# Order of the weight splits in the first two units, and another queue for the second layer's weights

**Trace summary.** The page is one execution under the profiler, slowest core; times in us unless marked ns, Lnnn a source line. Parts: engine busy times, 40 slices in busy tenths (PEclk is TensorE's granted clock), DMA queues, the critical chain, the costliest instruction groups (busy, mean ns, idle before and its releaser), DMA issues.

```text
span 2322.6 us, 53682 instructions
## 1 busy us (share of the span) xinstructions
PE 2274.9 (98%) x21674; PEld 1811.0 (78%) x21674; DVE 1779.5 (77%) x3373; ACT 927.2 (40%) x1754; POOL 917.4 (40%) x983
## 2 busy tenths in 40 slices
PE   6899999999999999999989999999999999999998
PEld 6678777788777788777877778877778877778875
DVE  8878888778787788787657677787777777777777
ACT  6344444444444443443423434333333333343332
POOL 3343443443444434434424334344344343343320
PEclk9999999999999999999999999999999999999999
DMA  7334454444445445445685454544554445545531
GB/s 225 82 83 119 116 118 116 114 122 123 102 117 131 105 123 132 102 111 127 185 232 120 105 120 120 130 119 111 117 123 117 130 106 112 130 109 129 130 96 62
DMA packets 493352, 282.91 MB, mean 122 GB/s; under 512 B 413744, under 2 KB 442288, under 8 KB 492080
## 3 DMA queue, kind: packets, MB, share of 16 engines
q1 hardware_dynamic: 493104, 279.48, 48.6%
HBM read 117.57 MB, written 62.72 MB: 78 GB/s over the span
## 4 chain that ended last, share of the span: by engine, by line
PE 92%; DVE 5%; DMA 1%; ACT 1%; issue 1%; POOL 0%; SPq 0%; DVEq 0%; ACTq 0%
PE ps_a L1661 10%; PE ps_a L1659 10%; PE ps_a L1663 10%; PE ps_a L1673 5%; PE ps_a L1677 5%; PE ps_a L1675 5%; PE ps_b L1661 5%; PE ps_b L1659 5%; PE ps_b L1663 5%; PE ps_b L1675 3%; PE ps_b L1673 3%; PE ps_b L1677 3%; PE ps_d L1661 2%; PE ps_d L1659 2%; PE ps_d L1663 2%; PE ps_s L1876 2%
## 5 line engine op out<-in xcount | busy, mean ns | idle before, releaser
L665 POOL TENSOR_TENSOR ring<-xr,ring 128x384 f16<-128x384 f32 x496 | 482.9, 987 | 738.3 <-ACT ring L815 738.3
L1659 PE MATMUL ps_a<-hop,w_hi 128*128 128x256 f16 x2232 | 609.5, 273 | 0.0
L1661 PE MATMUL ps_a<-hop,w_hi 128*128 128x256 f16 x2232 | 609.4, 273 | 0.0
L1663 PE MATMUL ps_a<-hop,w_lo 128*128 128x256 f16 x2232 | 609.2, 273 | 0.0
L863 ACT ACTIVATE m_hi<-stage 128x512 f16<-128x512 f32 x279 | 174.9, 627 | 383.8 <-DVE stage L1193 218.3
L1205 DVE TENSOR_TENSOR m_lo<-stage,m_hi 128x512 f16<-128x512 f32 x279 | 215.4, 772 | 140.5 <-ACT m_hi L863 140.5
L1659 PE MATMUL ps_b<-hop,w_hi 128*128 128x256 f16 x1116 | 304.2, 273 | 1.1 <-DVE stage L1187 1.1
L1661 PE MATMUL ps_b<-hop,w_hi 128*128 128x256 f16 x1116 | 304.2, 273 | 0.0
L1663 PE MATMUL ps_b<-hop,w_lo 128*128 128x256 f16 x1116 | 304.2, 273 | 0.0
L815 ACT ACTIVATE ring<-xr 128x384 f16<-128x384 f32 x496 | 250.9, 512 | 80.3 <-DMA hop<-ring 63.6
L1659 PEld LDWEIGHTS ps_a<-hop,w_hi 128*128 128x128 f16 x2232 | 218.8, 98 | 36.7 <-issue 0.3
(11 more groups left out here) (345 smaller groups left out, 5291.3 us busy)
## 6 DMA issues: line engine op xcount, KB each, us to landing
h_rows<-z SPq DMA_DIRECT2D x64, 384.0 KB, 3.0
xr<-h_rows SPq DMA_DIRECT2D x64, 384.0 KB, 3.7
xr<-x_rows SPq DMA_DIRECT2D x62, 384.0 KB, 4.0
res<-x_rows SPq DMA_DIRECT2D x62, 384.0 KB, 4.0
out<-z SPq DMA_DIRECT2D x62, 384.0 KB, 3.0
mask<-adj_rows SPq DMA_DIRECT2D x32, 256.0 KB, 2.7
hop<-ring SPq DMA_TRANSPOSE x496, 2.8
next_m<-res SPq DMA_DIRECT2D x54, 128.0 KB, 2.1
```

The source lines that it names most:

```text
L665: nc.gpsimd.tensor_tensor(to[:, 1, :], piece_at(pair_rows(r), i), to[:, 0, :], ALU.subtract).then_inc(s_lo, 1)
L1659: nc.tensor.matmul(to, w_hi[:, i, w, k, at], h[:, k, :], start=(fresh and oo == 0 and k == 0), stop=False, skip_group_check=True)
L1661: nc.tensor.matmul(to, w_hi[:, i, w, k, at], h[:, HK + k, :], start=False, stop=False, skip_group_check=True)
L1663: ins = nc.tensor.matmul(to, w_lo[:, i, w, k, at], h[:, k, :], start=False, stop=(k == HK - 1), skip_group_check=True)
```

**Timings so far.**

| what | us |
| --- | --- |
| median of 3 runs | 2324.15 (2321.97 to 2324.46) |
| the profiled execution's own time | 2324.35 |
| its span, first to last instruction | 2322.6 |
| TensorE (PE) busy | 2274.9 (98%), 21674 matmuls |
| VectorE (DVE) busy | 1779.5 (77%) |
| ScalarE (ACT) busy | 927.2 (40%) |
| GpSimd (POOL) busy | 917.4 (40%) |
| mean granted TensorE clock | 0.995 of full speed |

**Computes.**

```python
h = jnp.maximum(_layernorm(x, axis=-1), 0.0)
for l in range(2):
    m_left = jnp.einsum('bsh,oh->bso', h, W_left[l])
    m_right = jnp.einsum('bsh,oh->bso', h, W_right[l])
    u_left = jnp.einsum('bih,bjh->bij', h, m_left) / temper
    u_right = jnp.einsum('bih,bjh->bij', h, m_right) / temper
    u = u_left * adj_tri + u_left * diag_mask + u_right * jnp.swapaxes(adj_tri, 1, 2)
    delta_exp_u = jnp.exp(u) * adj
    attention = delta_exp_u / (jnp.sum(delta_exp_u, axis=2, keepdims=True) + 1e-10)
    h_lin = jnp.einsum('bsh,oh->bso', h, W_lin[l]) + b_lin[l]
    ctx = jnp.matmul(attention, h_lin)
    h = jax.nn.relu(_layer_norm(ctx, ln_a[l], ln_b[l]))
out = x + h
```

**Modification.** Three things are done. In units 0 and 1 VectorE and ScalarE take the splits of the weights in another order: the low parts of `m` are written ahead of splits that stood before them, and the raw sums and splits of chunk 7 (before: in unit 0) and chunk 8 (before: early in unit 1) come in unit 1 behind `m_low(n, par, 1, 21)`. The counts of the semaphore that PE and the queues wait on (`W_ORDER`) follow. The loads of the second layer's weights are issued from ScalarE's instruction list instead of SyncE's, those of `wv` with the high and the low part together. At the very start two low parts of the first rows change places with splits of chunks 0 and 1.

```diff
--- before.py
+++ after.py
@@ -293,8 +293,8 @@
         def sums_of(chunks):
             return [(c, step) for c in chunks for step in (2, 3)]
 
-        W_ORDER = (blocks_of((0, 1)) + blocks_of((2, 3)) + sums_of((0, 1)) + sums_of((2, 3)) + blocks_of((4, 5))
-                   + blocks_of((6, 7, 8)) + sums_of((4, 5)) + sums_of((6,)) + sums_of((7,)) + sums_of((8,)))
+        W_ORDER = (blocks_of((0, 1)) + blocks_of((2, 3)) + sums_of((0, 1)) + blocks_of((4, 5))[:2] + sums_of((2, 3))
+                   + blocks_of((4, 5))[2:] + blocks_of((6, 7, 8)) + sums_of((4, 5, 6, 7, 8)))
 
 
         def w_count(c, step):
@@ -453,23 +453,6 @@
                         to = next_v[s, :, at, own * PART:own * PART + width]
                     sp.dma_start(to, part_split[:, s, 0:count, 0:width]).then_inc(s_part_out, 16)
 
-
-            def load_weights(job):
-                parts = JOB_PARTS * (job + 1) if job < 3 else PARTS
-                sp.wait_ge(s_part_out, 128 * parts)
-                sp.wait_ge(s_p[4], 5 * (NGROUP - 1) + (job + 1 if job < 3 else 5))
-                for s, home in enumerate((w_hi, w_lo) if job < 3 else ()):
-                    sp.dma_start(home[:, job].rearrange("p w k c -> p (w k c)"),
-                                 next_m[job, s].rearrange("p w f -> p (w f)")).then_inc(s_home[job], 16)
-                if job == 3:
-                    sp.dma_start(wv_hi[:].rearrange("p w k c -> p (w k c)"),
-                                 next_v[0].rearrange("p w f -> p (w f)")).then_inc(s_home[job], 16)
-
-
-            def load_low_weights():
-                sp.dma_start(wv_lo[:].rearrange("p w k c -> p (w k c)"),
-                             next_v[1].rearrange("p w f -> p (w f)")).then_inc(s_home[3], 16)
-
             def load_rows(n, layer, j):
                 r = 2 * (n + 1) + j
                 sp.wait_ge(s_lo, pieces_until(r - 1))
@@ -540,8 +523,6 @@
                 if has_next(n):
                     place["buf"] = 1 - par
                     load_rows(n, nl, 0)
-                if begins:
-                    load_weights(2)
                 if has_part(n):
                     load_part(n)
                 if first:
@@ -563,7 +544,6 @@
                 if begins:
                     sp.wait_ge(s_v12, 2 * fast_before(NGROUP))
                     sp.dma_start(blin_bc[:], b_lin[1:2, :].broadcast_to([P, H])).then_inc(s_blin, 16)
-                    load_weights(3)
                 if before == 1:
                     load_res(n - 1, 0)
                     load_res(n - 1, 1)
@@ -575,8 +555,6 @@
                     place["pair"] = 0
                     for i in (A11, A12, A21, A22):
                         transpose(n, r, i)
-                if begins:
-                    load_low_weights()
                 if has_part(n):
                     keep_part(n, 0)
                 if has_before(n):
@@ -600,8 +578,6 @@
                     keep_part(n, 1)
                 if has_before(n):
                     store(n - 1, before, 3)
-                if ends:
-                    load_weights(0)
                 if begins:
                     sp.wait_ge(s_z2, 4 * NGROUP)
                     sp.dma_start(a_bc[:], ln_a[1:2, :].broadcast_to([P, H])).then_inc(s_ab, 16)
@@ -610,8 +586,6 @@
                     place["pair"] = 1
                     for i in (A11, A12, A21, A22):
                         transpose(n, r + 1, i)
-                if ends:
-                    load_weights(1)
                 if has_part(n):
                     keep_part(n, 2)
                 if first:
@@ -779,6 +753,18 @@
                 for step in (2 * half, 2 * half + 1):
                     hi(c, step)
 
+
+            def load_weights(job):
+                act.wait_ge(s_part_out, 128 * (JOB_PARTS * (job + 1) if job < 3 else PARTS))
+                act.wait_ge(s_p[4], 5 * (NGROUP - 1) + (job + 1 if job < 3 else 5))
+                for s, home in enumerate((w_hi, w_lo) if job < 3 else (wv_hi, wv_lo)):
+                    if job < 3:
+                        nc.scalar.dma_start(home[:, job].rearrange("p w k c -> p (w k c)"),
+                                            next_m[job, s].rearrange("p w f -> p (w f)")).then_inc(s_home[job], 16)
+                    else:
+                        nc.scalar.dma_start(home[:].rearrange("p w k c -> p (w k c)"),
+                                            next_v[s].rearrange("p w f -> p (w f)")).then_inc(s_home[job], 16)
+
             def part_hi(n, step):
                 q = n - 2
                 if step == 0:
@@ -929,50 +915,53 @@
                 m_high(n, par, 0, 12)
                 h_hi(r, A12)
                 h_hi(r, A21)
+                m_high(n, par, 0, 21)
+                hi(4, 0)
+                hi(5, 0)
+                h_hi(r, A22)
                 weight_hi(2, 1)
-                m_high(n, par, 0, 21)
+                m_high(n, par, 1, 11)
                 weight_hi(3, 1)
-                h_hi(r, A22)
-                m_high(n, par, 1, 11)
-                for step in (0, 1, B12):
+                for step in (1, B12):
                     hi(4, step)
                     hi(5, step)
+                m_high(n, par, 1, 22)
                 h_hi(r, S2)
-                m_high(n, par, 1, 22)
+                for c in (6, 7, 8):
+                    hi(c, 0)
+                m_high(n, par, 1, 12)
                 h_hi(r, S3)
-                for step in (0, 1, B12):
+                m_high(n, par, 1, 21)
+                for step in (1, B12):
                     for c in (6, 7, 8):
                         hi(c, step)
-                m_high(n, par, 1, 12)
                 h_hi(r, S1)
-                m_high(n, par, 1, 21)
+                bias_hi(n)
                 h_hi(r, S4)
-                weight_hi(4, 1)
                 place["pair"] = 1
                 m_high(n, par, 2, 11)
-                bias_hi(n)
+                m_high(n, par, 2, 22)
                 relu(r + 1, 0, nl)
                 relu(r + 1, 1, nl)
+                h_hi(r + 1, A11)
+                m_high(n, par, 2, 12)
+                weight_hi(4, 1)
+                h_hi(r + 1, A12)
+                m_high(n, par, 2, 21)
+                h_hi(r + 1, A21)
                 weight_hi(5, 1)
-                h_hi(r + 1, A11)
-                m_high(n, par, 2, 22)
-                h_hi(r + 1, A12)
-                h_hi(r + 1, A21)
-                m_high(n, par, 2, 12)
                 h_hi(r + 1, A22)
-                m_high(n, par, 2, 21)
-                weight_hi(6, 1)
                 bank_v_high(n, par, 0, 11)
                 h_hi(r + 1, S2)
                 bank_v_high(n, par, 0, 22)
                 h_hi(r + 1, S3)
+                weight_hi(6, 1)
                 softmax(n)
                 bank_v_high(n, par, 0, 12)
                 h_hi(r + 1, S1)
                 bank_v_high(n, par, 1, 11)
                 h_hi(r + 1, S4)
                 bank_v_high(n, par, 0, 21)
-                weight_hi(7, 1)
                 bank_v_high(n, par, 1, 22)
                 bank_v_high(n, par, 1, 12)
                 bank_v_high(n, par, 1, 21)
@@ -985,6 +974,7 @@
                     first_unit(n, par, nl, r)
                     return
                 before = not after_plain(n)
+                ends, begins = is_unit(n, NGROUP - 1), is_unit(n, NGROUP)
                 place["pair"] = 0
                 t1(n, par, 0)
                 if before:
@@ -997,8 +987,8 @@
                 if has_part(n):
                     part_hi(n, 0)
                 u4(n, par, 0)
-                if is_unit(n, 1):
-                    weight_hi(8, 1)
+                if begins:
+                    load_weights(3)
                 if prep:
                     relu(r, 0, nl)
                     relu(r, 1, nl)
@@ -1014,6 +1004,8 @@
                     h_hi(r, A22)
                 m_high(n, par, 0, 21)
                 u2(n, par, 1)
+                if ends:
+                    load_weights(0)
                 if sums:
                     h_hi(r, S2)
                 m_high(n, par, 1, 11)
@@ -1027,11 +1019,17 @@
                 if has_part(n):
                     part_hi(n, 1)
                 m_high(n, par, 1, 12)
-                if sums:
+                if sums and not is_unit(n, 1):
                     h_hi(r, S4)
                 m_high(n, par, 1, 21)
+                if is_unit(n, 1):
+                    weight_hi(7, 1)
+                    weight_hi(8, 1)
+                    h_hi(r, S4)
                 if is_unit(n, UNITS - 1):
                     last_weights(n)
+                if ends:
+                    load_weights(1)
                 u2(n, par, 2)
                 place["pair"] = 1
                 m_high(n, par, 2, 11)
@@ -1058,6 +1056,8 @@
                 if has_part(n):
                     part_hi(n, 2)
                 m_high(n, par, 2, 21)
+                if ends:
+                    load_weights(2)
                 if prep:
                     h_hi(r + 1, A22)
```

(51 more changed lines are left out.)

**Forecast.** TensorE, busy 98% of the span, was taken as the bound, with about 27 us to win in three stretches. Terms 7 + 4.5 - 10 + 8 = 9.5 us less gave 2315 us, 2305 to 2325 in 8 of 10 cases.

**Outcome.** The edit hardly moved the run time (+0.29%).

The changed kernel took 2330.86 us (median of 7 runs, 2326.55 to 2332.46) against 2322.85 us before (7 runs, 2321.97 to 2324.46): a ratio of 1.0029, 95% interval 1.0019 to 1.0038. It is slower by 8.0 us by the medians, by 6.7 us by the ratio.

The account below looks back on a forecast made before the run.

Parts of the forecast that it names:

- Unit 0, 7 us gained: Unit 0: scores wait for m's low part behind six weight splits, 6.51 us; new order gains 7 us of 10.5.
- The contexts of unit 1 (the products with the attention), 4.5 us gained: Unit 1: chunk 8's sums no longer stand ahead of the contexts, about 4.5 of 5.7 us gained.
- The block behind the second job of unit 1, 10 us lost: Unit 1: chunks 7 and 8 keep ScalarE from its next bank read about 12 us, TensorE has 5; 10 us lost.
- the main case: Whole kernel: 7 + 4.5 - 10 + 8 = 9.5 us less, about 2314.6 us.
- its slow case: Chunk 7 and 8 sums at 1.25 us add 5, row loads and clock 8 more, unit 16 gains only 3: 2333 us.
- Unit 16, 8 us gained: Unit 16: weights on ScalarE's queue remove most of the stall behind a 9.65 us store; 8 us of 11 gained.
- Its ceiling of 27 us: Three stretches, units 0, 1 and 16: idle 7.1, 3.9, 7.6 us plus lowered clock 3.4, 1.8, 3.6 us; about 27 us.

**Why the prediction was wrong.**

The prediction was 9.5 us faster; the kernel became about 8 us slower (2330.86 us against 2322.85). **The main cause is the move of the raw sums and splits of weight chunks 7 and 8 into one block behind the second job of unit 1.** With the weights' loads back on SyncE the kernel took 2326.37 us; with these sums and splits put back too, and nothing else changed, 2318.44 us. The move costs 7.9 us net, more than the 4.7 us by which the new order of the other splits, with the loads as before, is faster than the old kernel (2318.44 against 2323.16 us). The loads on ScalarE's queue are the second loss: 2.9 us when they are the only edit (2326.05 against 2323.16), and 4.5 us on top of the other parts (2330.86 against 2326.37).

Of the prediction's four terms, three had the right sign and about the right size, by the start of the same matmul before and after (a minus: earlier than before):

- *Unit 0, 7 us gained*, since the low parts of `m` no longer stand behind the splits. Measured 6.3 us in the profiled execution (from +0.9 us at the first matmul to -5.4 us at the start of unit 1), and 5.3 to 6.3 us in the traces of all five kernels with this order. As forecast, VectorE stays full there (busy 16.2 of the 17 us from 58 to 75 us) and TensorE still waits, but less.
- *The contexts of unit 1 (the products with the attention), 4.5 us gained* by taking chunk 8's sums away from in front of them. Measured 4.4 us (-5.4 to -9.8). Some 1.5 us of it are the granted clock: in a trace with the old order of unit 1 the same wait of 2.7 us came without a fall of the clock, and this stretch took 1.5 us less than in the trace before.
- *The block behind the second job of unit 1, 10 us lost.* Measured 13.0 us (-9.8 to +3.2). The mechanism was as forecast. VectorE's part of the block took 10.0 us, and ScalarE came to its next read of a bank of TensorE's results 9.9 us after its last work ahead of the block (forecast: about 12). TensorE waited 6.6 us for this read, and 2.1 us for a sum that VectorE made only after the next rows had come, whose load waits for the splits. What was left out of the main case is the granted clock: around and behind these two waits TensorE was busy for 8.3 us at a clock of 0.50, where it was at 1.00 before, which costs some 4 us. The prediction had the fall of the clock only in its slow case. Which of the two waits sets the end was settled by a run: with ScalarE's read moved ahead of its part of the splits the first wait went, two others of 3.7 and 6.2 us came, and unit 2 began no earlier. The long chain is splits, transposes, load of the rows, their statistics.
- *Unit 16, 8 us gained.* **This is the step that failed.** Measured 1.0 us lost in the profiled execution (+3.2 at unit 15 to +4.3 at unit 17), 2.9 us lost by the timed runs with this edit alone. One trace is not sharper than about 1 us here: with the loads on SyncE this stretch came out between 1.1 us shorter and 0.7 us longer than before in three traces. The prediction saw a store that took 9.65 us behind 2 MB of weights in one queue, took the queue's order for the cause, and let "most of this stall" go with a second queue. The store did go from the chain: the 6.6 us for which a context waited are gone. But the weights' 12 MB then run beside whatever the first queue moves. The three pairs of loads for the weights of `m` also came 12 to 15 us earlier, so that the second pair is issued at 1137.6 us, just ahead of a load of rows at 1137.9 us; before, this load of rows went 2.5 us ahead of the first pair. That load of 2 x 384 KB took 10.6 us to land in place of 4.0, single transposes took 8 to 11 us, and TensorE lost 4.4 us between 1140 and 1170 us where it had no gap before, and 3.9 us more at the scores of unit 16.

That the bytes do this, and not ScalarE's issuing, was shown by leaving the loads where the change put them with a seventh of the bytes: the load of rows took 3.8 us, TensorE had no gap from 1140 to 1170 and from 1190 to 1230 us, and the kernel took 2317.86 us, 13 us less. In that run unit 17 began 10.4 us earlier against before than unit 16 did: this is about what the weights cost at the turn of the layers, in the old kernel too, and the change only moved this cost. On its page "DMA: Bandwidth & Descriptors", section "Issuing engines are not separate DMA queues", the Trainium skill says that transfers from the sync, scalar and gpsimd engines run on the same 16 DMA engines and interleave, and that issuing from several saves only the time to issue. The trace agrees: 10.6 us in place of 4.0.

The sum with measured terms, by the trace: 0.9 - 6.3 - 4.4 + 13.0 + 1.0 + 0.5 (from unit 17 to the end) = 4.7 us, as the profiled execution has it. The medians lie 8.0 us apart; the other 3.3 us are in neither trace, and where they lie is not known.

Two readings of the prediction were off besides. Its ceiling of 27 us puts the lowered clock on idle time too: TensorE was busy for 5.0, 3.4 and 4.6 us at the clock of 0.50 in the three stretches, which costs 6.5 us and not 8.8. And its slow case, 2333 us, came near the measured time by luck: in it the block lost 23 us, 5 of them by sums at 1.25 us each, and unit 16 still gained 3 us; the sums ran at 0.57 us each, the block lost 13.0 us, and unit 16 gained nothing.

What stays open: whether the loads on ScalarE's queue would gain if they were issued behind the load of rows, as on the old queue, was not tried, so the second queue and the earlier time of the loads are not told apart. Nor was VectorE's sum moved ahead of the statistics of the next rows, which would test the chain in unit 1 directly.

**What to carry to other kernels.**

Work that is taken out of a stretch where it hurts needs a place where its followers have slack, not only its own engine: before it is moved, list what waits for its last result, here the transposes into its raw buffer, the rows loaded behind those and the statistics of these rows. The order within a queue was also a priority here: large loads moved to a second queue and issued earlier no longer blocked the store behind them, and slowed the load of rows that had stood ahead of them from 4.0 to 10.6 us. When a wait goes and the time stays, compare the start of the same instruction in both traces; it shows at once where the gain was given back.

**What the runs showed of the hardware.**

Two queues that moved at once did not finish in proportion to their bytes: beside 2688 KB of weights, which landed in 11.4 us, 768 KB of rows took 10.6 us, nearly as long (before, issued 2.5 us ahead of the weights in one queue, 4.0 us). The queue of the rows also held transposes and stores at that time, so no share of the two queues can be read from this. A transpose that lands in 2.8 us by the median of the page took 10.7 us beside 4 MB of weights, and 2.8 us by the median in the same stretch with a seventh of these bytes.
